# Layer-norm sums folded to 64 rows and the last head's scores in four banks, in a transformer block with two sign-weight MLPs around attention

## The edit

The last head takes its scores from four banks, the fourth being a bank that held maxima. Its tiles of exponentials are placed otherwise, other tiles go to GpSimd's adds and to the accumulating DMAs (three and eight, as before), and the scaling of the second projection chunk goes from GpSimd to VectorE. In the norm, VectorE adds rows 64 to 127 of the sum to rows 0 to 63 (an add, a copy across partitions, an add of 64 rows), writes the high part of the 64 rows to rows 0 to 63 of one tile and the low part to rows 64 to 127, and TensorE multiplies that tile once. Only the first mean keeps two products. The high part of `wo`, which ScalarE made in one piece of 128x2048 in head 1, is made in four pieces of 128x512. Some steps of the norm of the last chunk, one weight split and the adding of one input change places.

```diff
+    def fold(self, dve, which, other):
+        nc, shifted = self.nc, self.work[0:ROWS, 0, :]          # ROWS = 64
+        nc.vector.tensor_tensor(self.sum[:], self.work[:, 0, :], self.work[:, other, :], ALU.add).then_inc(self.folding, 1)
+        dve.wait_ge(self.folding, 2 * which + 1)
+        nc.vector.tensor_copy(shifted, self.sum[ROWS:P, :]).then_inc(self.folding, 1)
+        dve.wait_ge(self.folding, 2 * which + 2)
+        return nc.vector.tensor_tensor(self.sum[0:ROWS, :], self.sum[0:ROWS, :], shifted, ALU.add)
+    def upper_part(self):
+        return self.nc.vector.tensor_copy(self.parts[0:ROWS, :], self.sum[0:ROWS, :])
+    def lower_part(self):
+        return self.nc.vector.tensor_tensor(self.parts[ROWS:P, :], self.sum[0:ROWS, :], f32(self.parts[0:ROWS, :]), ALU.subtract)
...
# Norm.centre and Norm.square_sums
-            ins = nc.vector.tensor_tensor(self.sum[:], self.work[:, 0, :], self.work[:, 1, :], ALU.add)
+            ins = self.fold(dve, 2 * N - 1, 1)                   # 2 * N for the squares
-            ins = nc.vector.tensor_copy(self.sum_hi[:], self.sum[:])
+            ins = self.upper_part()
-            ins = nc.vector.tensor_tensor(self.sum_lo[:], self.sum[:], f32(self.sum_hi[:]), ALU.subtract)
+            ins = self.lower_part()
...
# Norm.tensor
-        nc.tensor.matmul(out[:], self.ones[:], self.sum_hi[:], start=True, stop=False)
-        nc.tensor.matmul(out[:], self.ones[:], self.sum_lo[:], start=False, stop=True).then_inc(self.pe, 1)
+        first = N == 0 and k == 0
+        ins = nc.tensor.matmul(out[:], self.ones[:], self.parts[:], start=True, stop=not first)
+        if first:
+            ins = nc.tensor.matmul(out[:], self.ones[:], self.first_lo[:], start=False, stop=True)
+        ins.then_inc(self.pe, 1)
...
# Ffn.steps, n == NCH - 2 of the second MLP
-            return ({6: (0, 1, 2, 3), 8: (4,), 9: (5, 6, 7, 8), ...}, {8: (0,), 11: (1,), 14: (2, 3)}, {8: 0, 10: 1}, 2)
+            return ({5: (0, 1, 2, 3), 7: (4,), 8: (5, 6, 7, 8), ...}, {7: (0,), 11: (1,), 14: (2, 3)}, {7: 0, 10: 1}, 1)
...
-LATE_SPLIT = {0: DT, 5: DT + 1}
+LATE_SPLIT = {0: DT, 2: DT + 1}
...
 def pooled(H):
-    return (0, 2, 4) if H == NH - 1 else ...
+    return (0, 2, 8) if H == NH - 1 else ...
 def moved(H):
-    return (1, 3, 5, 6, 7, 9, 10, 11) if H == NH - 1 else ...
+    return (1, 3, 4, 5, 6, 7, 10, 11) if H == NH - 1 else ...
-LAST_AT = {0: 0, 2: 2, 4: 4, 5: 5, 6: 6, 7: 7, 8: 3, 9: 2, 10: 5, 11: 6, 12: 3, 13: 4, 14: 2, 15: 7}
+LAST_AT = {0: 0, 2: 2, 4: 4, 5: 5, 6: 6, 7: 7, 8: 3, 9: 2, 10: 4, 11: 5, 12: 2, 13: 3, 14: 6, 15: 7}
...
+    def score_bank(self, H, kt, q):
+        return (self.s_ps + self.m_ps[2:3])[q] if H == NH - 1 else self.s_ps[(UNITS * H + kt * QC + q) % SR]
     def scores(self, pe, H, kt, q):
         i = UNITS * H + kt * QC + q
-        if i >= SR:
-            pe.wait_ge(self.exp_done, i - SR + 1)
-        self.nc.tensor.matmul(self.s_ps[i % SR][:], ...
+        old = i - SR
+        if H == NH - 1:
+            old = i - QC if kt > 0 else max(x for x in range(i - q - SR, i - q) if x % SR == q % SR)
+        if old >= 0:
+            pe.wait_ge(self.exp_done, old + 1)
+        self.nc.tensor.matmul(self.score_bank(H, kt, q)[:], ...
...
+        WO_AFTER = (3, 5, 7, 9)
-        MAKE2 = {2: 5, 4: 2, 5: 6, 7: 3, 10: 7}
+        MAKE2 = {4: 5, 6: 2, 7: 6, 9: 3, 12: 7}
# sync and vector, q/k/v chunk 0: store and add_input of the last chunk of the first MLP
-                        if (n, t) == (0, 7):
+                        if (n, t) == (0, 10):
# gpsimd
-                        if H == LAST and kt == 5:
-                            oproj.pool_scale(pool, 1)
# vector
+                        if H == LAST and kt == 5:
+                            oproj.scale(dve, 1)
# scalar
-                        if H == 1 and kt == 8:
+                        if H == 1 and kt in WO_AFTER:
+                            dt = WO_AFTER.index(kt)
-                            nc.scalar.activation(flat(wo[0][:]), flat(wo_raw[:]), ACT.Copy).then_inc(wo_done, 1)
+                            nc.scalar.activation(wo[0][:, dt, :], wo_raw[:, dt, :], ACT.Copy).then_inc(wo_done, 1)
```

More of the change, by code:

```diff
@@ L30 @@
 HI1_AT, LO1_AT, X1_AT, CENT_AT, WORK_AT = 128, 136, 144, 152, 160
-SUM_AT, SUM_HI_AT, SUM_LO_AT, VAR_AT = 168, 170, 172, 174
+SUM_AT, SUM_HI_AT, FIRST_LO_AT, VAR_AT = 168, 170, 172, 174
 HI0_AT, LO0_AT, INV_AT, TMP_AT, HID_AT = 176, 184, 192, 194, 196
@@ L62 @@
 NV, NA = 18, 4
+ROWS = P // 2
 HALF = (slice(0, DT // 2), slice(DT // 2, DT))
@@ L77, in __init__ @@
         self.sum = c.sb("norm_sum", SUM_AT, [P, CH])
-        self.sum_hi, self.sum_lo = c.sb("norm_sum_hi", SUM_HI_AT, [P, CH], F32R), c.sb("norm_sum_lo", SUM_LO_AT, [P, CH], F32R)
+        self.parts = c.sb("norm_sum_parts", SUM_HI_AT, [P, CH], F32R)
+        self.first_lo = c.sb("norm_first_lo", FIRST_LO_AT, [P, CH], F32R)
         self.var = c.sb("norm_var", VAR_AT, [P, CH])
@@ L84, in __init__ @@
         self.first, self.first_squared = c.sem("norm_first"), c.sem("norm_first_squared")
+        self.folding = c.sem("norm_folding")
     def vector(self, dve, k, N, x, lo, hi):
@@ L134, in square_sums @@
         if i == 1:
-            ins = nc.vector.tensor_tensor(self.sum[:], self.work[:, 0, :], self.work[:, 1, :], ALU.add)
+            ins = self.fold(dve, 2 * N, 1)
         elif i == 2:
-            ins = nc.vector.tensor_copy(self.sum_hi[:], self.sum[:])
+            ins = self.upper_part()
         elif i == 3:
-            ins = nc.vector.tensor_tensor(self.sum_lo[:], self.sum[:], f32(self.sum_hi[:]), ALU.subtract)
+            ins = self.lower_part()
         ins.then_inc(self.dve, 1)
@@ L180, in vector_first @@
         nc.vector.tensor_tensor(self.sum[:], work[:, 0, :], work[:, 1, :], ALU.add).then_inc(self.dve, 2)
-        for k in (2, 3):
-            self.vector(dve, k, 0, None, None, None)
+        dve.wait_ge(self.dve, 2)
+        nc.vector.tensor_copy(self.parts[:], self.sum[:]).then_inc(self.dve, 1)
+        dve.wait_ge(self.dve, 3)
+        nc.vector.tensor_tensor(self.first_lo[:], self.sum[:], f32(self.parts[:]), ALU.subtract).then_inc(self.dve, 1)
         dve.wait_ge(self.pe, 1)
@@ L197, in vector_first_squares @@
         dve.wait_ge(self.first, 6)
-        self.nc.vector.tensor_tensor(self.sum[:], work[:, 0, :], work[:, 2, :], ALU.add).then_inc(self.dve, 2)
+        self.fold(dve, 0, 2).then_inc(self.dve, 2)
         for k in (9, 10):
@@ L494, in steps @@
         if n == NCH - 2:
-            return ({6: (0, 1, 2, 3), 8: (4,), 9: (5, 6, 7, 8), 11: (9,), 12: (10,), 13: (11, 12, 13), 14: (14, 15), 15: (16, 17)},
-                    {8: (0,), 11: (1,), 14: (2, 3)}, {8: 0, 10: 1}, 2)
+            return ({5: (0, 1, 2, 3), 7: (4,), 8: (5, 6, 7, 8), 11: (9,), 12: (10,), 13: (11, 12, 13), 14: (14, 15), 15: (16, 17)},
+                    {7: (0,), 11: (1,), 14: (2, 3)}, {7: 0, 10: 1}, 1)
         return ({6: (0, 1, 2, 3), 8: (4,), 9: (5, 6), 10: (7, 8, 9, 10), 13: (11,), 14: (12,), 15: (13, 14, 15)},
@@ L794, in pooled @@
 def pooled(H):
-    return (0, 2, 4) if H == NH - 1 else tuple(range(0, KT, 2)) + ((KT - 1,) if H < NH - 2 else ())
+    return (0, 2, 8) if H == NH - 1 else tuple(range(0, KT, 2)) + ((KT - 1,) if H < NH - 2 else ())
 def moved(H):
-    return (1, 3, 5, 6, 7, 9, 10, 11) if H == NH - 1 else tuple(range(1, KT - 1, 2))
-LAST_AT = {0: 0, 2: 2, 4: 4, 5: 5, 6: 6, 7: 7, 8: 3, 9: 2, 10: 5, 11: 6, 12: 3, 13: 4, 14: 2, 15: 7}
+    return (1, 3, 4, 5, 6, 7, 10, 11) if H == NH - 1 else tuple(range(1, KT - 1, 2))
+LAST_AT = {0: 0, 2: 2, 4: 4, 5: 5, 6: 6, 7: 7, 8: 3, 9: 2, 10: 4, 11: 5, 12: 2, 13: 3, 14: 6, 15: 7}
 def place(H, kt):
@@ L1031, in scalar_tile @@
             act.wait_ge(self.s_ready, UNITS * H + QC * kt + q + 1)
-            self.nc.scalar.activation(into[:, q * CH:(q + 1) * CH], self.s_ps[(UNITS * H + kt * QC + q) % SR][:], ACT.Exp,
+            self.nc.scalar.activation(into[:, q * CH:(q + 1) * CH], self.score_bank(H, kt, q)[:], ACT.Exp,
                                       scale=SCALE).then_inc(self.exp_done, 1)
+    def score_bank(self, H, kt, q):
+        return (self.s_ps + self.m_ps[2:3])[q] if H == NH - 1 else self.s_ps[(UNITS * H + kt * QC + q) % SR]
     def scores(self, pe, H, kt, q):
         i = UNITS * H + kt * QC + q
-        if i >= SR:
-            pe.wait_ge(self.exp_done, i - SR + 1)
-        self.nc.tensor.matmul(self.s_ps[i % SR][:], self.k_st[H % NB][0:KM, kt * P:(kt + 1) * P],
+        old = i - SR
[3 more added lines that the diff above has]
+            pe.wait_ge(self.exp_done, old + 1)
+        self.nc.tensor.matmul(self.score_bank(H, kt, q)[:], self.k_st[H % NB][0:KM, kt * P:(kt + 1) * P],
                               self.q_st[H % NB][0:KM, q * CH:(q + 1) * CH], start=True, stop=True).then_inc(self.s_ready, 1)
@@ L1325, in _ @@
                         att.pool_tile(pool, H, kt)
-                        if H == 1 and kt == 9:
-                            pool.wait_ge(wo_done, 1)
```

(6 more changed lines are left out.)

## What the kernel has to compute

```python
def reference(x, w_q, w_k, w_v, w_o, up, down, up_scale, down_scale, output_scale):
    # x: (2, 2048, 512) float32; 16 heads of 32; up (2048, 512), down (512, 2048)
    def layernorm(x):
        m = mean(x, -1); v = var(x, -1)
        return (x - m) / sqrt(v + 1e-5)
    def ffn(x):
        h = relu(einsum('bsd,hd->bsh', x, sign(up)) * up_scale)
        return einsum('bsh,dh->bsd', h, sign(down)) * down_scale * output_scale
    def attention(x):
        q, k, v = heads(x @ w_q.T), heads(x @ w_k.T), heads(x @ w_v.T)
        p = softmax(q @ k.T / sqrt(32))
        return merge(p @ v) @ w_o.T
    x = x + 0.5 * ffn(layernorm(x))
    x = x + attention(layernorm(x))
    return x + 0.5 * ffn(layernorm(x))
```

## Where the time went without the edit

| what | value |
|---|---|
| time, median of 3 runs | 2901.47 us (2899.18 to 2901.48) |
| the profiled execution's own time | 2901.52 us |
| its span | 2899.5 us |
| TensorE (PE) busy, weight loads (PEld) | 2861.1 us (99%), 1950.4 us |
| VectorE (DVE), ScalarE (ACT), GpSimd (POOL) busy | 2041.2 us, 1599.4 us, 1376.6 us |
| share of TensorE in the chain that ended last | 94% |
| TensorE's mean granted clock | 0.996 |

### One profiled run, no edit

One profiled execution on the slowest core, in us unless ns is written; L12 is line 12 of the kernel. 1 busy time (PEld: TensorE's weight loads), 2 busy tenths in 40 slices (PEclk: granted clock), 3 DMA queues, 4 the chain that ended last, 5 costly groups with the idle time before them and its releaser, 6 DMA issues.

```text
span 2899.5 us, 37958 instructions
## 1 busy us (share of the span) xinstructions
PE 2861.1 (99%) x14288; PEld 1950.4 (67%) x14288; DVE 2041.2 (70%) x3036; ACT 1599.4 (55%) x2847; POOL 1376.6 (47%) x488
## 2 busy tenths in 40 slices
PE   8999999999999999999999999999999999999999
PEld 6888888787755555555555555555555468888877
DVE  5655556768888888888888888888888436555553
ACT  6344434332276677766676766676766654333333
POOL 0000000000089888988898989888898720000000
PEclk9999999999999999999999999999999999999999
DMA  5111102556389999999999999999999862222210
GB/s 189 32 56 29 30 29 80 189 192 191 135 174 192 202 195 202 200 205 196 197 203 202 199 201 201 198 201 200 198 204 212 187 181 59 58 59 58 59 30 29
DMA packets 184375, 424.28 MB, mean 146 GB/s; under 512 B 89728, under 2 KB 90752, under 8 KB 148224
## 3 DMA queue, kind: packets, MB, share of 16 engines
q0 software_dynamic: 31824, 231.75, 38.9%
q1 hardware_dynamic: 152368, 190.11, 23.8%
HBM read 121.91 MB, written 67.63 MB: 65 GB/s over the span
## 4 chain that ended last, share of the span: by engine, by line
PE 94%; DVE 2%; DMA 1%; ACT 1%; issue 1%; POOL 0%; SPq 0%; DVEq 0%; ACTq 0%; POOLq 0%
PE bank L1045 18%; PE bank L1041 16%; PE bank L1072 16%; PE bank L601 16%; PE bank L624 15%; PE bank L743 7%; PE bank L451 3%; PE bank L1099 1%; DMA att_dma_acc<-att_p 1%; PE bank L240 0%; PE bank L241 0%; ACT att_p L1032 0%; DMA x_out<-downT 0%; DVE qkv_o_lo L707 0%; DVE norm_cent L118 0%
## 5 line engine op out<-in xcount | busy, mean ns | idle before, releaser
L963 DVE TENSOR_REDUCE att_row_max<-bank 128x1 f32<-128x512 f32 x2048 | 1253.6, 679 | 240.8 <-PE bank L1045 240.7
L1032 ACT ACTIVATE att_p<-bank 128x512 f32<-128x512 f32 x1792 | 907.2, 620 | 355.4 <-PE bank L1041 352.4
L912 POOL TENSOR_TENSOR att_acc<-att_acc,att_p 128x2048 f32<-128x2048 f32 x217 | 1076.4, 4960 | 40.1 <-ACT att_p L1032 35.7
L1045 PE MATMUL bank<-att_k,att_q 96*128 96x512 f32 x2048 | 835.4, 410 | 2.7 <-DVE att_row_max L963 2.6
L1041 PE MATMUL bank<-att_q,att_k 98*128 98x512 f32 x2048 | 812.7, 399 | 10.6 <-ACT att_p L1032 10.6
L1045 PEld LDWEIGHTS bank<-att_k,att_q 96*128 96x128 f32 x2048 | 388.7, 190 | 281.7 <-DVE att_row_max L963 161.7
L1041 PEld LDWEIGHTS bank<-att_q,att_k 98*128 98x128 f32 x2048 | 386.0, 189 | 136.3 <-ACT att_p L1032 28.0
L573 ACT ACTIVATE ffn_hid<-bank,up_s 128x512 f32<-128x512 f32 x256 | 176.1, 688 | 519.1 <-PE bank L601 506.6
L521 DVE TENSOR_TENSOR ffn_hid_lo<-ffn_hid,ffn_hid_hi 128x512 fp32r<-128x512 f32 x256 | 175.6, 691 | 393.6 <-ACT ffn_hid_hi L576 393.6
L1072 PE MATMUL bank<-att_p,att_v 128*32 128x512 f32 x3584 | 443.1, 605 | 0.0
L601 PE MATMUL bank<-hi,ffn_up_w 128*128 128x512 f32 x1024 | 401.6, 392 | 5.5 <-DVE lo L189 4.2
(11 more groups left out here) (116 smaller groups left out, 2380.8 us busy)
## 6 DMA issues: line engine op xcount, KB each, us to landing
att_dma_acc<-att_p POOLq DMA_DIRECT2D x161, 1024.0 KB, 10.2
att_dma_acc<-att_dma_acc POOLq DMA_DIRECT2D x30, 1024.0 KB, 12.3
att_dma_acc<-att_acc POOLq DMA_DIRECT2D x30, 1024.0 KB, 7.4
att_q<-q_hi SPq DMA_DIRECT2D x64, 256.0 KB, 4.0
att_k<-k_hi SPq DMA_DIRECT2D x64, 256.0 KB, 7.1
x<-x_after_ffn SPq DMA_DIRECT2D x15, 1024.0 KB, 7.4
x_after_ffn<-x_out SPq DMA_DIRECT2D x8, 1024.0 KB, 9.6
q_hi<-qkv_o_hi SPq DMA_DIRECT2D x32, 256.0 KB, 2.0
```

The costliest lines, as they stand in the source:

```text
L912: self.nc.gpsimd.tensor_tensor(self.acc[H % 2][:], a[:], self.tile(H, kt)[:], ALU.add).then_inc(self.summed, 1)
L963: self.nc.vector.tensor_reduce(self.row_max[odd][:, qt, q:q + 1], m[:], axis=AX.X, op=ALU.max).then_inc(self.m_read, 1)
L1032: self.nc.scalar.activation(into[:, q * CH:(q + 1) * CH], self.s_ps[(UNITS * H + kt * QC + q) % SR][:], ACT.Exp, scale=SCALE).then_inc(sel ...
L1045: self.nc.tensor.matmul(m[:], self.q_st[T % NB][0:KQ, qt * P:(qt + 1) * P], self.k_st[T % NB][0:KQ, q * CH:(q + 1) * CH], start=True, stop ...
```

## Expected

TensorE was taken to bound the kernel, busy for 99% of the span. The terms 10.8 + 3 + 6.5 - 1 - 1.5 = 17.8 us less gave 2883.7 us, predicted as 2884 us, 8 times in 10 between 2878 and 2893.

## Measured

New time over old: 0.9956, so close to no change.

The changed kernel takes 2886.95 us (median of 6 runs, 2886.03 to 2892.98) against 2901.01 us before (median of 6 runs): a ratio of 0.9956, 95% interval 0.9946 to 0.9966. The profiled execution took 2886.03 us, its span is 2884.0 us against 2899.5 us.

What follows compares the result with a forecast made beforehand.

Steps and rivals of the forecast that it cites:

- 47 products at 0.23 us: Norm statistics on TensorE: removing the second product of 47 of 48, each worth 0.23 us, saves 10.8 us.
- 1 us of waits in the first variance and 1 to 2 us in the last head: Norm: VectorE's longer chain costs 1 us in the first variance and 1 to 2 us in the last head's norm.
- nearly all products stand a step or more behind their inputs: Norm products on TensorE: nearly all are scheduled a step or more after their inputs; present waits only 12.8 us.
- The total of 12.8 us of waits: TensorE's waits before norm products in the kernel before: 12.8 us, about 9 us of it at the kernel's start.
- The copy of `wo` in four pieces, 3 us less: Heads before the last: a 3.3 us TensorE wait for exponentials stands at the large copy; four pieces return about 3 us.
- Four banks and new places, 6 to 7 us less over ten tiles: Last head's last ten tiles: four banks and new places save 6 to 7 us, before the norm's 1 to 2 us.
- The route by which the kernel would end slower: Schedule slack used up: TensorE waits for each fold in full, 52 us, kernel about 2934 us; chance of slower 0.04.

## Afterwards

### Why the total was near and its largest term wrong

The prediction was 2884 us (2878 to 2893), and the kernel takes 2886.95 us. **The main cause of the gain is waits taken from TensorE in the heads: the last head with four banks and new places, and the copy of `wo` in four pieces.** With these two parts alone the ratio to the kernel before is 0.9955 (0.9940 to 0.9970), as much as the whole change's 0.9956. How the gain divides between the two is read from traces and not shown by times: taking either one back out of the whole change costs 2.9 us by the ratio (0.9966 each), with overlapping intervals. The products taken out of the norm, the largest term of the prediction, give almost nothing: the fold alone on the kernel before gives 0.9990 (0.9979 to 1.0001), and the whole change without it is at 0.9944, not slower than with it.

- *47 products at 0.23 us, 10.8 us less, with 1 us of waits in the first variance and 1 to 2 us in the last head.* This step failed, at the sentence that nearly all products stand a step or more behind their inputs. The price of a product was slightly low: 24 products fewer in twelve chunks of the MLPs are 7.0 us, 0.29 us each. But the norm's products, which waited 3.7 us behind the kernel's start, now waited 14.4 us in ten places. By stage, the fold costs 3.2 us in the first chunk (66.3 against 63.1 us without it), 4.6 us in q/k/v (301.4 against 296.8 us) and 2.3 us in the second MLP's first chunk (76.3 against 74.0 us). In q/k/v VectorE is busy for 78% of the time before the change (233 of 300.5 us) and has the splits of every projection, the norm and the first row maxima in its order: with fourteen folds of 1.1 us there, two of the waits for row maxima grew from 0.3 to 1.6 us (the third was 1.9 us and is 1.8 us). The total of 12.8 us of waits was read as "the rest has slack"; it says nothing of how much slack each of the others has.
- *The clock behind a wait.* The prediction had no term for it. Behind five waits of 1.9 to 3.5 us the granted clock fell to half in the kernel after; one of them is that of the first variance, where the fold stands in VectorE's way. These rows are the 10 us around it (window, length, busy times of PE, PEld, DVE, ACT and POOL, then the granted clock, DMA share, GB/s), first of the kernel before:

```profile
20.00:30.00 10.00, 9.44 (x40) 7.43 (x40) 6.04 (x10) 9.21 (x11) 0.00 (x0) 1.00 0.61 221
```

then of the kernel after:

```profile
20.00:30.00 10.00, 7.26 (x26) 5.48 (x25) 6.14 (x10) 6.86 (x8) 0.00 (x0) 0.83 0.65 237
```

  and of the kernel without any fold:

```profile
20.00:30.00 10.00, 8.26 (x37) 6.54 (x36) 5.78 (x10) 9.22 (x11) 0.00 (x0) 1.00 0.61 223
```

  A clock of 0.83 over 10 us is 3.4 us at 1.2 instead of 2.4 GHz, 1.7 us of work not done, on top of the wait of 2.74 us.
- *The copy of `wo` in four pieces, 3 us less.* Right that the long copy holds up exponentials, wrong in the wait that was read for it, and near in size by luck: the wait behind the copy was 1.45 us, in head 1; the 3.3 us read from the list of waits was another wait, in head 30, and it is still there (3.5 us). The two traces show 3.4 us less in heads 0 and 1 because the clock had also fallen to half behind the short wait in the kernel before. In two other kernels with the copy in one piece (the whole change but for this, and the fold alone) the wait was 1.45 and 1.49 us with the clock at 1.00, and these heads were 95.6 us long against 93.9 us, 1.7 us. By the ratio one piece costs 2.9 us (0.9966 against 0.9956), with overlapping intervals.
- *Four banks and new places, 6 to 7 us less over ten tiles, 1 to 2 us of it lost to the norm.* Right in mechanism and by the two traces in size: the last head is 5.8 us shorter, where the sum had 6.5 us less 1.5 us for the norm. With three banks ScalarE idled 0.6 us before each group of four exponentials, with four it runs twelve in a row. But part of the 5.8 us is chance: with the old last head put back into the changed kernel it is 60.8 us long, and 60.1 us with the fold alone on the kernel before, against 62.5 us before the change, and in neither did a tile wait for a DMA as it did then. That leaves 4.1 us for the change of the last head. The loss to the norm was foreseen in place (1 to 2 us) but given to the fold; a wait of 3.05 us stands there without any fold, and the last section tells what it goes with.
- *What was left out: the moved steps.* The split and the added input in the first q/k/v chunk took out a wait of 2.9 us and the half clock behind it (q/k/v takes 296.8 us with them and 300.7 us without them, both without a fold), and the norm of the last chunk a step earlier took out one of 1.95 us. They had been in the diff and were given no term. They made the room that the folds used up, and so hid part of what the folds cost: in q/k/v the folds cost 1.3 us in the old order and 4.6 us in the new one. By whole times their worth is not proved (0.9944 with them, 0.9955 without, with overlapping intervals).

The sum was 17.8 us and came to 12.8 us by the ratio (0.0044 x 2901), 14.1 us by the medians. That the total came so near is luck: the errors of a term too large and of terms left out have opposite signs. The route by which the kernel would end slower, every fold waiting in full for 52 us (its terms add up to 2933 and not 2934 us), did not come: ten of 47 products waited. With the fold kept only where no product waited for it, the kernel takes 2877.88 us, ratio 0.9926 (0.9911 to 0.9941).

### What to carry to other kernels

A product less on the busiest engine is paid for by work ahead of it on another; go through the consumers one by one and compare the added time with the slack of each, since a sum of present waits doesn't tell how near the others are to waiting. Apply such a trade only where the feeding engine is ahead: here 28 of the 47 folds, kept alone, gave 5.7 us (2877.88 against 2883.62 us without any fold), and the other 19 took it back (ratio 0.9926 with the 28, 0.9956 with all 47). And when a diff also moves steps, price each move by the wait that stands at that place, as these small waits cost their length and, in some of the traces, a stretch of half clock.

### What the runs showed of the hardware

**A VectorE operation with two operands in SBUF took three to five times as long beside a GpSimd operation on tensors.** The squaring of 128x2048 in the last head took 2.29 us before and 6.68 us after. VectorE of the kernel after (start us, us, instruction):

```profile
2306.97 6.68 DVE L238 TENSOR_TENSOR norm_work<-norm_cent 128x2048 f32<-128x2048 f32 x1
```

GpSimd of the same kernel:

```profile
2306.28 5.22 POOL L937 TENSOR_TENSOR att_acc<-att_acc,att_p 128x2048 f32<-128x2048 f32 x1
```

and what came of it on TensorE, which stood until the variance's parts were there:

```profile
2318.04 0.49 PE L263 MATMUL bank<-norm_sum_parts,ones_mean 128*128 128x512 f32 x1 [3.42 <-DVE norm_sum_parts L139]
```

GpSimd's add ended at 2311.50, and the squaring ended 2.15 us later, about its own length. Before the change an add of 128x1024 (usually 1.22 us) took 5.83 us in the same way behind GpSimd's scaling of the projection's input. The Trainium skill's page "SBUF — State Buffer", section "SBUF: two separate sides", says that VectorE and GpSimd share a pair of ports as an exclusive lock held for the whole instruction, which a VectorE operation with two SBUF inputs needs against a GpSimd operation that reads SBUF. The trace agrees: 6.68 us against 2.29 us. Before the change the collision met an add ahead of the mean; with the new last head it meets operations ahead of the variance, with or without the fold. Without any fold the same add of GpSimd met the two subtractions just ahead of the squaring (busy 7.52 us together, and 2.36 us before the change), and the variance's product still waited 3.05 us:

```profile
2300.38 7.52 DVE L158 TENSOR_TENSOR lo<-norm_cent,hi 128x1024 fp32r<-128x1024 f32 x2
...
2313.32 0.50 PE L277 MATMUL bank<-norm_sum_parts,ones_mean 128*128 128x512 f32 x1 [3.05 <-DVE norm_first_lo L151]
```

With the fold and the old last head the squaring took 2.28 us, and this product did not wait. That the collision is what makes it wait is argued from these rows; no run took the collision away alone.

**The granted clock falls behind short waits, but not each time.** In the kernel after, half clock followed the waits of 2.74, 2.70, 3.50, 3.42 and 1.93 us, and none followed those of 1.60 to 1.78 us in q/k/v. The same wait of 1.45 us in head 1 had it behind it before the change (0.86 over 10 us) and not with `wo` put back into one piece (1.00). Nor is the length alone what decides: with the fold only where there is slack a wait of 3.03 us in q/k/v had none behind it. The Trainium skill's page "TensorE: Matmul & The Clock Gate", section "What's actually happening", says that the array's clock is halved by a gate that follows how busy TensorE has been; both levels stand in these rows, 1.00 and stretches at half.

**Sixty-four rows cost VectorE what 128 cost**: 684 against 692 ns for an add of 512 columns, 423 ns for the copy of 64 rows to other partitions. A product taken out gave 0.29 us, where the distance between starts was 0.24 us at the norm's products. The other 0.05 us stand just behind: in the first MLP's second chunk the ten products from the second one of a pair on took 2.33 us (96.30 to 98.63 us) before the change, and the ten from the single one on took 2.28 us (99.19 to 101.47 us) after it. Why they are further apart behind a pair no run here shows.
